# Gram products one slot behind the turn of rows, and beside the mixed rows in PSUM

### What does this kernel compute?

```python
x = layer_norm(dense_t @ Wd.T, gd, bd)
y = layer_norm(jnp.einsum('bnd,ed->bne', sparse_t, Ws), gs, bs)   # sparse_t: tbl_i[ids[:, i]], (512, 26, 64)
y = jnp.einsum('bne,pn->bep', y, Wsi)
y = layer_norm(y, gsi, bsi)
y = jnp.swapaxes(y, 1, 2)
T = jnp.concatenate([x[:, None, :], y], axis=1)                   # (512, 33, 128)
Z = jnp.einsum('bnd,bmd->bnm', T, T)
Zflat = Z[:, TRIL_I, TRIL_J]                                      # (512, 528)
out = layer_norm(Zflat @ Wl.T, gl, bl)
z = out * mask                                                    # 384 of 512 in use
...
h = jnp.concatenate([z, r_dense_t], axis=1)
h = jnp.maximum(h @ W_top1 + b_top1, 0.0)
h = jnp.maximum(h @ W_top2 + b_top2, 0.0)
y = h @ W_top3
```

### What was edited?

In slot n TensorE now takes window n-4 through the channel weights, mixes window n-3, forms the pairwise products of window n-5, multiplies window n-1 by the gram matrix and turns the rows of window n, in this order. The steps of the blocks are put at other slots and places. The gram products lie in bank 1 beside the mixed rows, the pairwise products in bank 6. The linear layer's output and the first layer's move from bank 6 to bank 7. The fifth set of features has a semaphore of its own and stands directly ahead of the products. The six `keep_clock` matmuls go. VectorE and ScalarE have their steps at the same new distances (rows_by_gram n-2, squares_of_channels n-4, scale_channels n-5 on VectorE; copy_turned n-1, copy_u n-3, square_channels n-4, copy_products n-5 on ScalarE) and in another order, left out below.

```diff
         etp = ps[:, 0, 0:2 * P].rearrange("p (i r) -> p i r", i=2)
-        qp = ps[:, 0, 2 * P:2 * P + 4 * D].rearrange("p (t d) -> p t d", d=D)
+        qp = ps[:, 1, 2 * P:2 * P + 4 * D].rearrange("p (t d) -> p t d", d=D)
         up = ps[:, 1, 0:HP]
-        gp = ps[:, 1, HP:HP + NG * C]
+        gp = ps[:, 6, 0:NG * C]
 
         vp = [ps[:, 2:4, 0:HP], ps[:, 4:6, 0:HP]]
...
-        five_bank = [tp] * LAST + [ps[:, 3, :]]
-        o_bank = [tp] * LAST
-        o_last = [ps[:, 2, 0:MAXD // 2], fp[:, 0:MAXD // 2]]
-        on_bank = [[fp] * 3] * LAST + [[ps[:, 3, :], tp, ps[:, 0, :]]]
-        l1_bank = [[tp] * 4] * LAST + [[ps[:, 4, :], ps[:, 4, :], ps[:, 5, :], ps[:, 5, :]]]
+        five_bank = [tp[:, 2 * P:3 * P]] * LAST + [ps[:, 3, 0:P]]
+        o_last = [ps[:, 2, 0:MAXD // 2], tp[:, 0:MAXD // 2]]
+        on_bank = [[fp] * 3] * LAST + [[ps[:, 3, :], fp, ps[:, 0, :]]]
+        l1_bank = [[fp] * 4] * LAST + [[ps[:, 4, :], ps[:, 4, :], ps[:, 5, :], ps[:, 5, :]]]
         l2_bank = [[fp] * 2] * (LAST - 1) + [[ps[:, 1, :]] * 2, [ps[:, 2, :], ps[:, 1, :]]]
-        l3_bank = [tp] * (LAST - 1) + [ps[:, 1, :], ps[:, 3, :]]
+        l3_bank = [tp[:, 3 * P:]] * (LAST - 1) + [ps[:, 1, 0:P], ps[:, 3, 0:P]]
...
-        SLOTS = N + 4
+        SLOTS = N + 6
         HD = [-1, -1, 0, 0, 1, 1, 2, 2]
         W5_SLOT = 4
+
+        FIVE_AT, THIRD_AT = 3, 10
         WLM_SLOT = 5
 
         def block_at(n, d, blocks=LAST):
 
 
-            k, r = divmod(n - d - (BW + 3), BW)
+            k, r = divmod(n - d - (BW + 4), BW)
             return k if r == 0 and 0 <= k < blocks else None
...
         @block.tensor
         def _(pe):
-            def keep_clock(bank, times):
-
-                for _ in range(times):
-                    nc.tensor.matmul(bank[:, 0:E], wg[:, :], wg[:, :], start=True, stop=True)
-
 
...
                 if m:
-                    pe.wait_ge(qe_done, m)
+                    pe.wait_ge(et_c, m)
                 for i, (t, _) in enumerate(pairs(w)):
...
                 pe.wait_ge(et_c, m + 1)
                 if m == 0:
                     pe.wait_ge(a_gram, 2)
+                    pe.wait_ge(a_s, 1)
+                if m:
+                    pe.wait_ge(qe_done, m)
+                if m >= 2:
+                    pe.wait_ge(u_copied, m - 1)
                 for i, (t, new) in enumerate(pairs(w)):
...
-                if m == 0:
-                    pe.wait_ge(a_s, 1)
                 if m:
                     pe.wait_ge(u_copied, m)
-                if m >= 3:
-                    pe.wait_ge(g_copied, m - 2)
+
+                pe.wait_ge(qe_done, min(m + 2, N))
                 halves = [pieces(2 * w), pieces(2 * w + 1)]
                 for i in range(max(map(len, halves))):
...
+            def products_copied(m):
+
+                if m:
+                    pe.wait_ge(g_copied, m)
+                k = block_at(m + 4, FIVE_AT)
+                if k is not None:
+                    pe.wait_ge(five_ok, k + 1)
+                k = block_at(m + 4, THIRD_AT, LAST - 1)
+                if k is not None:
+                    pe.wait_ge(y_ok, k + 1)
+
             def products(m):
                 c, w = divmod(m, NW)
                 pe.wait_ge(t_ok, m + 1)
                 pe.wait_ge(x_in, c + 1)
-                pe.wait_ge(u_copied, min(m + 3, N))
                 if m == 0:
                     pe.wait_ge(fill_ok, 4)
-                else:
-                    pe.wait_ge(g_copied, m)
+                    pe.wait_ge(hd_ok, 4)
                 for g in range(NG):
                     for j in range(4):
                         s = WIN * w + 4 * g + j
@@ -871,23 +887,24 @@
...
-                    last.then_inc(fa_t, 1)
-                    return
+                last.then_inc((fa_t, fb_t)[h], 1)
+
+            def turn_five(k):
+                pe.wait_ge(zb_ok, 2 * k + 2)
                 if k == 0:
                     pe.wait_ge(zclear, 3)
                 for j, (start, step) in enumerate(SHORT_AT):
-                    last = nc.tensor.matmul(five_bank[k][PROJ * j:PROJ * (j + 1), 0:BLK],
+                    last = nc.tensor.matmul(five_bank[k][PROJ * j:PROJ * (j + 1), :],
                                             ZT[:, strided(start, step, PROJ)], ident, start=True, stop=True)
-                last.then_inc(fb_t, 1)
+                last.then_inc(five_t, 1)
...
             def out_pass(k, at, first=False):
                 rows, part, i = passes[at]
-                return nc.tensor.matmul(o_bank[k], rows[:, i, :], part[:, i, :], start=first, stop=False)
+                return nc.tensor.matmul(fp, rows[:, i, :], part[:, i, :], start=first, stop=False)
 
             def out_five(k):
-                pe.wait_ge(f_ok, 2 * k + 2)
-                if k == 0:
-                    pe.wait_ge(a_w5, 1)
-                return nc.tensor.matmul(o_bank[k], zf5[:, :], wl5[:, :], start=False, stop=True)
+                pe.wait_ge(five_ok, k + 1)
+                return nc.tensor.matmul(fp, zf5[:, :], wl5[:, :], start=False, stop=True)
 
             def out_products(k, part):
                 if part == 0:
-                    pe.wait_ge(f_ok, 2 * k + 2)
+                    pe.wait_ge(zlo_ok, k + 1)
                     if k == 0:
                         pe.wait_ge(wl_ok, NQ)
                 if part == 1 and k == 0:
                     pe.wait_ge(wl_lo_ok, NQ)
-                if part == 2:
-                    pe.wait_ge(zlo_ok, k + 1)
                 for at in range(NQ * part, NQ * (part + 1)):
...
             hidden_dense(1)
             for n in range(SLOTS):
+                if 0 <= n - 4 < N:
+                    to_channels(n - 4)
+                if n == 0:
+                    turn_x()
+                if 0 <= n - W5_SLOT < NT:
+                    shift_weights(n - W5_SLOT)
+                k = block_at(n, 3)
+                if k is not None:
+                    turn_tiles(k, 0)
+                k = block_at(n, 7, LAST - 1)
+                if k is not None:
+                    turn_out(k)
+                k = block_at(n, 4, LAST - 1)
+                if k is not None:
+                    out_products(k, 0)
+                k = block_at(n, 3)
+                if k is not None:
+                    turn_tiles(k, 1)
                 if 0 <= n - 3 < N:
-                    to_channels(n - 3)
-                if 0 <= n - 2 < N:
-                    mix_rows(n - 2)
-                if n in (9, 13):
-                    keep_clock(tp, 3)
-                if n < N:
-                    turn_rows(n)
-                k = block_at(n, 3)
-                if k is not None:
-                    turn_tiles(k, 1)
-                k = block_at(n, 7, LAST - 1)
-                if k is not None:
-                    turn_out(k)
+                    mix_rows(n - 3)
+                if n == N + 5:
+                    first_layer(LAST - 1, 0)
+                    first_layer(LAST - 1, 1)
+                if n == N + 0:
+                    out_products(LAST - 1, 0)
+                k = block_at(n, 9, LAST - 1)
+                if k is not None:
+                    second_layer(k, 0)
                 if n == N + 2:
-                    turn_out(LAST - 1)
-                k = block_at(n, 2)
-                if k is not None:
-                    turn_tiles(k, 0)
-                k = block_at(n, 5)
-                if k is not None:
-                    out_products(k, 2)
-                k = block_at(n, 4)
-                if k is not None:
-                    out_products(k, 0)
-                k = block_at(n, 4)
-                if k is not None:
-                    out_products(k, 1)
-                k = block_at(n, 9, LAST - 1)
-                if k is not None:
-                    second_layer(k, 0)
-                k = block_at(n, 5)
-                if k is not None:
-                    out_five(k).then_inc(o_done, 1)
+                    out_five(LAST - 1).then_inc(o_done, 1)
                 k = block_at(n, 8, LAST - 1)
                 if k is not None:
                     first_layer(k, 0)
                     first_layer(k, 1)
-                if 0 <= n - 4 < N:
-                    products(n - 4)
+                k = block_at(n, 9, LAST - 1)
+                if k is not None:
+                    second_layer(k, 1).then_inc(m2_done, 1)
                 k = block_at(n, 8, LAST - 1)
                 if k is not None:
                     first_layer(k, 2)
                     first_layer(k, 3).then_inc(m1_done, 1)
-                k = block_at(n, 9, LAST - 1)
-                if k is not None:
-                    second_layer(k, 1).then_inc(m2_done, 1)
-                k = block_at(n, 10, LAST - 1)
-                if k is not None:
-                    third_layer(k)
-                if n == 0:
-                    turn_x()
                 if n == 1:
                     sums_of_x()
+                if n == N + 1:
+                    out_products(LAST - 1, 2)
```

(166 more changed lines are left out.)

63 lines of the change are left out of this document (15 added, 48 removed).

### Where does the old version spend its time?

One profiled execution on the slowest core, in us unless ns is written; L12 is line 12 of the kernel. 1 busy time (PEld: TensorE's weight loads), 2 busy tenths in 40 slices (PEclk: granted clock), 3 DMA queues, 4 the chain that ended last, 5 costly groups with the idle time before them and its releaser, 6 DMA issues.

```text
span 167.8 us, 5298 instructions
## 1 busy us (share of the span) xinstructions
PE 150.4 (90%) x2159; PEld 119.1 (71%) x2159; DVE 115.8 (69%) x317; ACT 99.5 (59%) x291; POOL 99.0 (59%) x108
## 2 busy tenths in 40 slices
PE   7278689898999979999899999999999999759994
PEld 5175466666668668876789878767898777559983
DVE  2535673867677989776977878679598767965510
ACT  3202437858876886765694679548866765823231
POOL 3777777777777777777777777777777500000000
PEclk9858999999999999999999999999999999999999
DMA  5931821117411111111111111111111100000000
GB/s 103 323 85 23 304 65 28 29 26 200 175 28 24 33 25 27 29 30 27 28 31 29 33 28 23 35 23 27 31 27 23 35 4 0 6 2 4 0 0 0
DMA packets 6380, 8.29 MB, mean 49 GB/s; under 512 B 3154, under 2 KB 4051, under 8 KB 6228
## 3 DMA queue, kind: packets, MB, share of 16 engines
q0 software_dynamic: 3328, 3.41, 9.1%
q1 hardware_dynamic: 2740, 4.37, 7.6%
q10 hardware_dynamic: 288, 0.17, 0.7%
HBM read 7.95 MB, written 0.00 MB: 47 GB/s over the span
## 4 chain that ended last, share of the span: by engine, by line
PE 76%; ACT 12%; DVE 6%; issue 3%; DMA 2%; ACTq 0%; DVEq 0%
PE ps L851 12%; PE ps L817 9%; PE ps L837 9%; PE ps L868 7%; PE ps L960 5%; PE ps L898 5%; ACT vsq L631 4%; PE ps L806 4%; PE ps L992 3%; PE ps L1029 3%; PE ps L1046 3%; DMA const_sb<-in_consts 2%; PE ps L1010 2%; ACT u L625 2%; PE ps L974 2%
## 5 line engine op out<-in xcount | busy, mean ns | idle before, releaser
L281 POOL DMA_INDIRECT emb<-in_tables,idx x104 | 98.8, 950 | 33.9 <-issue 31.4
L631 ACT ACTIVATE vsq<-ps 128x512 f32<-128x512 f32 x32 | 19.1, 598 | 14.6 <-PE ps L851 13.5
L837 PE MATMUL ps<-mix,es 128*64 128x64 f32 (+5 forms) x320 | 25.3, 280 | 0.5 <-ACT sumx L610 0.5
L837 PEld LDWEIGHTS ps<-mix,es 128*64 128x64 f32 x320 | 20.0, 136 | 5.2 <-issue 0.7
L851 PE MATMUL ps<-u,wg 64*128 64x128 f32 x256 | 22.9, 297 | 0.0
L412 DVE TENSOR_REDUCE ss<-vsq 128x16 f32<-128x512 f32 x32 | 21.7, 678 | 0.7 <-ACT vsq L631 0.7
L868 PEld LDWEIGHTS ps<-T 128*32 128x32 f32 x1024 | 11.7, 110 | 14.7 <-DVE T L422 8.5
L422 DVE TENSOR_TENSOR T<-ps,r 128x512 f32<-128x512 f32 x32 | 21.8, 680 | 0.1
L388 DVE TENSOR_TENSOR qe<-ps,emb 128x256 f32<-128x256 f32 (+2 forms) x32 | 11.9, 370 | 14.4 <-PE ps L817 14.1
L868 PE MATMUL ps<-T 128*32 128x34 f32 x1024 | 14.8, 198 | 7.3 <-ACT u L625 4.1
L817 PE MATMUL ps<-gram,et 128*128 128x128 f32 (+1 forms) x112 | 19.3, 290 | 0.6 <-ACT et L615 0.5
(11 more groups left out here) (137 smaller groups left out, 217.2 us busy)
## 6 DMA issues: line engine op xcount, KB each, us to landing
emb<-in_tables,idx POOLq DMA_INDIRECT x104, 2.4
wl_sb<-in_wlt SPq DMA_DIRECT2D x1, 1280.0 KB
w_sb<-in_w SPq DMA_DIRECT2D x2, 512.0 KB, 5.1
w_sb<-in_w SPq DMA_DIRECT2D x1, 768.0 KB
dn<-in_dense_t SPq DMA_DIRECT2D x1, 512.0 KB, 4.1
wsi_sb<-in_wsi_rows SPq DMA_DIRECT2D x1, 208.0 KB, 4.0
hot_sb<-in_hot SPq DMA_DIRECT2D x1, 160.0 KB, 3.9
wd_sb<-in_wdt SPq DMA_DIRECT2D x1, 128.0 KB, 4.6
```

The costliest lines, as they stand in the source:

```text
L281: nc.gpsimd.indirect_dma_start(emb[:, c % NBUF, t, :], None, tables, bass.IndirectOffsetOnAxis(ap=idx[:, at:at + 1], axis=0),).then_inc(ga ...
L631: nc.scalar.activation(vsq[:, m % 2, :].rearrange("p (h c) -> p h c", h=2), vp[m % 2], ACT.Square).then_inc(sq_ok, 1)
L837: last = nc.tensor.matmul(up[D * h:D * h + D, PROJ * s0:PROJ * (s0 + ns)], es[:, c % 2, t, :], mix[:, t, at:at + ns, :].rearrange("p b q - ...
```

### How fast was the old version?

| | before |
|---|---|
| device time, median of 3 | 171.62 us (171.22 to 171.97) |
| profiled execution: its own time / its span | 169.61 us / 167.8 us |
| PE busy | 150.4 us, 90% of the span |
| DVE / ACT / POOL busy | 115.8 / 99.5 / 99.0 us |
| granted clock of TensorE, mean | 0.98 |
| PE busy from 84 to 144 us | 58.9 of 60 us |
| PE busy from 144 to 156 us | 9.5 of 12 us |

### Did it help?

Slower: a run takes 2.0% more time than it did.

The changed kernel takes 173.52 us (median, 173.10 to 174.54) against 171.45 for the kernel before beside it: a ratio of 1.0197, with an interval of 1.0134 to 1.0260. It is slower by 2.1 us.

A forecast was written before the change was run, and what follows sets the result against it. GpSimd's gathers were taken to bound the slots: -0.7 us won there, +0.7 for the longer queue, -0.2 in the chain, about -0.2 in sum, taken as -0.5 since timed runs may win more: 171.1 us, range 169.2 to 172.7.

The forecast's parts named there:

- a change of tile mode costs 0.16 us and one falls away in each of 32 slots, 5.1 us of TensorE's time: In TensorE's slots: one change of tile mode less per slot, about 0.16 us each, frees 5.1 us of its time.
- 0.7 us for the six: On TensorE: dropping the six clock-keeping products adds 0.7 us to the 5.1 us of time freed.
- the gathers take back most of a gain in the slots: In the slots: GpSimd issues gathers regardless of TensorE, so beyond about 0.7 us the rest of the 5.1 becomes idle time.
- 0.7 us was still to be won at the last turn of rows: Last window: its gather lands at 134.6 us, TensorE turns the rows at 135.3, so at most about 0.7 us is gained.
- the longer queue costs 0.7 us: Behind the last turn: one more group of channels (0.65 us) and mixed rows (0.75), half absorbed by idle time, +0.7 us.
- the chain ahead of the last products gives back 0.2: Last pairwise products wait 1.70 us for ScalarE and VectorE; without the third block's affine steps this may save 0.2 us.
- the strongest way to the other side: Third block's later output norm holds up TensorE around the last products for 1.5 us, giving 173.0 us; slower has chance 0.24.
- timed executions are 2 us above the profiled one, and so may hide a gain: Timed runs are 2 us longer than the profiled one; if TensorE lags more in them, the change can win more.

### Why was the prediction wrong?

All times from start to start, in us. "Few gathers" is a kernel that leaves out the gathers of chunks 3 to 7, 65 of 104, and takes for the later windows the rows that are already there; its row for the order before is its longest execution of four. "First" and "second" are two executions of the same kernel.

| trace | last turn of rows | from there to the third block's first layer | that layer | span |
|---|---|---|---|---|
| before, first | 135.31 | 13.66 | 2.78 | 167.8 |
| before, second | 136.00 | 13.87 | 4.00 | 169.9 |
| before, few gathers | 135.26 | 13.88 | 5.28 | 170.6 |
| changed, first | 136.09 | 15.28 | 4.19 | 171.6 |
| changed, second | 135.60 | 15.28 | 4.20 | 171.1 |
| changed, few gathers | 132.78 | 15.28 | 4.18 | 168.3 |
| changed, 8 unread matmuls behind the slots | 136.26 | 15.29 | 2.78 | 170.4 |

**The main cause.** The change lengthened the path behind the last gather by 1.4 to 1.6 us (15.28 in each of three traces of the changed order against 13.66 to 13.88; 0.2 us of the 13.87 and 13.88 is the last pairwise products at the lower clock), and what it shortened in front of that gather was hidden behind the stream of gathers anyway. That stream is the slower of the two: the 26 gathers of a block take 32.5 to 33.1 us, TensorE's steps of a block 31.7 to 31.8. With most gathers left out the changed order takes the same time as the order before, 169.82 and 169.94 us; with all gathers they take 173.52 and 171.45. Without them it reaches the last turn of rows 2.5 us sooner and spends 1.4 of it again behind. With all gathers the sooner is not to be had (136.09 and 135.60 against 135.31 and 136.00), and the 1.4 us stay. In the second traces of both kernels, where the clock falls in both, the spans differ by 1.2 us: -0.4 for the last turn of rows, +1.4 behind it, +0.2 for the layer.

**That a change of tile mode costs 0.16 us and one falls away in each of 32 slots, 5.1 us of TensorE's time: wrong in number.** The count of the slot's five basic steps was right, but a block's steps of 128x128 were put between two of the small modes, and in six of a block's eight slots they bring the fifth change back. From the turn of window 3 to the last turn the rows have nine changes fewer, 1.4 us by this price, and not one for each slot. One block takes 31.70 us against 31.77 with the gathers out of the way. The gain was real only in the early slots: from the turn of window 3 to that of window 12 the changed kernel takes 30.11 us, the kernel before 32.35, with the same steps in both. Of those 2.2 us, 0.8 are three of the dropped clock-keeping matmuls, 0.5 three changes of mode and 0.5 shorter waits; 0.4 us stay open. The clock-keeping matmuls were themselves mis-sized: the prediction has 0.7 us for the six, and three of them took 0.77 us in the kernel before, so that they are 1.5. That a change of mode costs time at all agrees with the Trainium skill, "TensorEngine Tiling (Array Packing)", Key Properties, by which it drains TensorE; the 0.16 us here is this trace's.

**That the gathers take back most of a gain in the slots: right.** By window 12 TensorE had caught up, and waited 2.38 us for the gathers of window 13; the granted clock was 0.70 from 64 to 68 us and 0.87 from 68 to 72 behind that, and at the turn of window 16 the changed kernel stood 0.9 us behind the kernel before. At window 27 it waited once more, for 1.04 us.

**That 0.7 us was still to be won at the last turn of rows: wrong.** It took the usual landing, 2.4 us behind the start of the last gather's instruction, for the time at which TensorE can begin. In four traces of the two kernels as they are TensorE began the last turn 2.7 to 3.5 us behind that start (4.0 to 5.2 in the three altered ones with all gathers), and in the second trace of the kernel before it waited for gathers at windows 25, 27 and 30. A wait at any of the last windows delays all that follow, whatever the last gather does. In that trace the kernel before was already paced by them at its end, and the changed kernel came out between 0.4 us sooner and 0.8 us later.

**That the longer queue costs 0.7 us and the chain ahead of the last products gives back 0.2: wrong by 0.9 to 1.1 us.** From the last turn of rows to the last group of channels it is 10.4 us instead of 9.4. The added group of channels and of mixed rows is 1.4 us, and the 0.7 us that TensorE stood idle there in the kernel before took in half of it, as predicted; but the linear layer's passes, now in four places instead of two, with more changes of mode around them, take 4.3 us instead of 4.0. The norm of the third block, now later, gave nothing back either: the last products came 4.0 us behind that group instead of 3.8, and the first layer 0.9 us behind them instead of 0.4 to 0.6. The prediction named this norm as the strongest way to the other side, at 1.5 us and 173.0 us; of the longer path 0.4 to 0.6 us lie there and 1.0 in the queue ahead, so that its time came near the measured one by luck. With the norm one slot earlier the kernel took 173.47 us (a ratio of 1.0061, 1.0010 to 1.0111), and in the one trace of it the last products waited 1.66 us instead.

**The clock behind the slots: not in the prediction.** In front of the third block's first layer TensorE idles for 2.7 us out of 4.9, the granted clock falls to 0.50, the 1.2 GHz level, and the layer takes 4.2 us in place of 2.8. Eight matmuls that nothing reads, put into that idle time, keep the clock at 1.00 and take the kernel from 173.35 to 171.47 us, level with the kernel before (0.9971, 0.9935 to 1.0007). This agrees with the Trainium skill, "TensorE: Matmul & The Clock Gate", HAM oscillation, by which a wait for data between bursts of matmuls can start the next burst at the slow clock; here it is a row of short waits. It does not by itself explain the difference between the kernels: the order before has such a stretch too, 2.2 us idle out of 4.2, and the fall in two of its three traces (one of them without most gathers). It fell in each of the three traces of the changed order without added matmuls, and no run put such matmuls into the kernel before. Where most gathers are left out, the table's rows put the changed order 1.1 us ahead, 2.5 less 1.4, and the medians there are level: a fall more often than before would explain it, but that is not shown. How much of the 2.1 us is such a fall stays open; 1.4 to 1.6 us are the longer path.

**That timed executions are 2 us above the profiled one, and so may hide a gain: the reading was wrong.** The first trace of the kernel before was simply a quick execution, with the clock held behind the slots and the last rows turned 0.7 us early; the second is 2.1 us longer, and 0.7 of it are late gathers, which the change cannot win back. I took the first one's slack and its layer of 2.8 us for the usual ones.

### What carries over to other kernels?

Where a stream of gathers at a fixed pace (here one each 1.25 us at its end) ends shortly before an engine gets to its data, split the engine's work at the last gather: only what lies behind it counts, and a deeper software pipeline moves work there. Count the changes of tile mode with every step that shares the slot, not with the basic ones alone. Where TensorE idles ahead of a burst of work, look at the granted clock in the burst, and in more than one trace.

### What did the runs show of the hardware?

- The clock can fall or hold in the same program: the kernel before had the first layer at 2.78 and 4.00 us in two traces, and at 5.28 us with most gathers left out, with the same waits of 0.49 and 1.70 us ahead of the last two groups of pairwise products.
- Two microseconds of unread matmuls (8 of 128x128 in float32, 0.26 us each) in 2.7 us of idle time held it at 1.00 and cost nothing on the path (15.29 us against 15.28).
- Catching up with a stream does not only cost the wait: behind the 2.0 us that TensorE waited for a gather in the longest execution of the kernel with 17 unread matmuls, the granted clock was 0.50 from 64 to 72 us, and the last rows were turned at 136.86 us, later than in any trace of the kernel before.
